# Gated attention and top-2 experts on one core: seam and first attention bodies re-ordered, and matmuls with unused results added on TensorE

**Trace summary.** The page is one execution under the profiler, slowest core; times in us unless marked ns, Lnnn a source line. Parts: engine busy times, 40 slices in busy tenths (PEclk is TensorE's granted clock), DMA queues, the critical chain, the costliest instruction groups (busy, mean ns, idle before and its releaser), DMA issues.

```text
span 509.8 us, 12091 instructions
## 1 busy us (share of the span) xinstructions
PE 429.9 (84%) x3150; PEld 382.3 (75%) x3151; DVE 290.4 (57%) x672; ACT 251.3 (49%) x501; POOL 214.7 (42%) x257
## 2 busy tenths in 40 slices
PE   3988889997998730299997899989979999999970
PEld 2768888887887620178887799978969999999970
DVE  2822685866788464456567544575865554445540
ACT  2545757755774550064574344645643444444430
POOL 1201354476676443405524354445345444444321
PEclk9997669987999985599999999999999999999996
DMA  8702232854316405155415822244212222222210
GB/s 257 227 9 81 84 123 84 291 93 75 125 44 204 127 7 161 32 177 154 85 33 156 236 42 41 41 116 111 41 22 44 38 41 41 41 41 41 31 23 11
DMA packets 44367, 46.29 MB, mean 91 GB/s; under 512 B 16705, under 2 KB 38849, under 8 KB 44209
## 3 DMA queue, kind: packets, MB, share of 16 engines
q1 hardware_dynamic: 30576, 27.27, 18.8%
q0 software_dynamic: 8512, 10.26, 12.2%
q10 hardware_dynamic: 5248, 8.39, 5.0%
HBM read 36.24 MB, written 9.73 MB: 90 GB/s over the span
## 4 chain that ended last, share of the span: by engine, by line
PE 71%; DVE 6%; DMA 6%; issue 5%; ACT 4%; ACTq 2%; POOL 1%; another core or an unknown queue 1%; DVEq 1%; POOLq 0%; SPq 0%
PE ps L792 20%; PE ps L772 17%; PE ps L636 10%; PE ps L781 6%; PE ps L612 6%; DMA meta_tab<-meta,slot_i 3%; PE ps L587 2%; PE ps L597 2%; DMA pairs<-in_L_ffn_ew_dram 2%; DVE w2l L924 1%; PE ps L761 1%; ACT d_sb L1199 1%; PE ps L562 1%; PE ps L647 1%
## 5 line engine op out<-in xcount | busy, mean ns | idle before, releaser
L435 POOL TENSOR_TENSOR spare<-half 128x1 f32<-128x1 f32 x100 | 40.8, 408 | 180.8 <-ACT pairs L1339 125.3
L792 PE MATMUL ps<-w2h,hTh 128*128 x312 | 90.9, 291 | 13.7 <-DVE hTl L1135 13.7
L792 PE MATMUL ps<-w2l,hTh 128*128 x312 | 88.2, 283 | 0.0
L792 PE MATMUL ps<-w2h,hTl 128*128 x312 | 88.1, 282 | 0.0
L1449 POOL DMA_INDIRECT out_dram<-pairs,meta_s x39 | 63.7, 1633 | 25.9 <-POOL spare L435 21.0
L792 PEld LDWEIGHTS ps<-w2h,hTh 128*128 128x128 f32 x312 | 59.1, 190 | 16.6 <-issue 16.6
L1339 ACT ACTIVATE pairs<-pairs,meta_s 128x256 f32<-128x256 f32 x39 | 19.9, 510 | 93.3 <-DVE pairs L1141 72.8
L792 PEld LDWEIGHTS ps<-w2l,hTh 128*128 128x128 f32 x312 | 58.6, 188 | 0.0
L792 PEld LDWEIGHTS ps<-w2h,hTl 128*128 128x128 f32 x312 | 58.6, 188 | 0.0
L1326 ACT ACTIVATE pairs<-ps 128x1024 f32<-128x1024 f32 x39 | 40.0, 1025 | 37.2 <-PE ps L772 20.2
L1126 DVE TENSOR_TENSOR pairs<-ps,b 128x512 f32<-128x512 f32 x78 | 50.2, 685 | 13.4 <-PE ps L781 13.4
(11 more groups left out here) (168 smaller groups left out, 841.9 us busy)
## 6 DMA issues: line engine op xcount, KB each, us to landing
pairs<-in_L_ffn_ew_dram SPq DMA_DIRECT2D x8, 1024.0 KB
pairs<-in_L_ffn_ew_dram ACTq DMA_DIRECT2D x8, 1024.0 KB
m_bc<-m_dram SPq DMA_DIRECT2D x14, 512.0 KB
pairs<-in_ctx_dram SPq DMA_DIRECT2D x8, 256.0 KB, 5.6
pairs<-in_x_dram SPq DMA_DIRECT2D x8, 256.0 KB, 6.0
out_dram<-xr SPq DMA_DIRECT2D x8, 256.0 KB
xf_tab<-xf SPq DMA_DIRECT2D x8, 256.0 KB
hbuf<-in_L_ffn_rw_dram SPq DMA_DIRECT2D x1, 1024.0 KB
```

Source lines behind the costliest of these rows:

```text
L435: step.inc(pool.tensor_tensor(spare[:], half[:, 0:1], half[:, 0:1], ALU.add))
L792: ins = pe.matmul(YP, t[:, m, :], w[:, bass.ds(place_of(code), 1), m, :].rearrange("p a n -> p (a n)"), start=first, stop=last)
```

**Old kernel.**

- Time before, median of 3 runs: 508.5 us (507.75 to 509.29)
- The profiled execution's own time: 511.67 us
- Its span in the trace: 509.8 us
- Mean granted TensorE clock: 0.924
- Busy: TensorE, VectorE, ScalarE, GpSimd: 84%, 57%, 49%, 42%

**Computes.**

```python
def _L0_xattn_ref(q, k, v, igate_w, igate_b, fgate_w, fgate_b, norm_w):
    # 8 heads of 32; the result is layer-normed by head and times norm_w
    gate_in = jnp.concatenate([q, k, v], axis=-1)
    ig = jnp.transpose(gate_in @ igate_w.T + igate_b, (0, 2, 1))
    fg = jnp.transpose(gate_in @ fgate_w.T + fgate_b, (0, 2, 1))
...
    log_f_cum = jnp.cumsum(jax.nn.log_sigmoid(fg), axis=-1)
    log_fg_mat = log_f_cum[:, :, :, None] - log_f_cum[:, :, None, :]
    log_D = jnp.where(ltr, log_fg_mat + ig[:, :, None, :], -jnp.inf)
    max_log_D = jnp.max(log_D, axis=-1, keepdims=True)
    D = jnp.exp(log_D - max_log_D)
    qk = jnp.einsum('bhsd,bhtd->bhst', qh, kh) / jnp.sqrt(jnp.float32(dh))
    C = qk * D
    normalizer = jnp.maximum(jnp.abs(jnp.sum(C, axis=-1, keepdims=True)), jnp.exp(-max_log_D))
    h = jnp.einsum('bhst,bhtd->bhsd', C / (normalizer + EPS_BACKEND), vh)
...

def _L0_ffn_ref(x, rw1, rb1, rw2, rb2, ew1, eb1, ew2, eb2):
    B, T, C, E, K, CAP, H = (8, 512, 256, 8, 2, 1024, 1024)
    logits = jax.nn.relu(x @ rw1 + rb1) @ rw2 + rb2
    vals, ids = jax.lax.top_k(logits, K)
    probs = jax.nn.softmax(vals, axis=-1)
...
    pos = jnp.cumsum(m, axis=0) - 1          # place of a token in its expert's list
...
    h = jax.nn.relu(jnp.einsum('enc,ech->enh', disp, ew1) + eb1[:, None, :])
    eo = jnp.einsum('enh,ehc->enc', h, ew2) + eb2[:, None, :]
    y = eo[ids_f, pos_c] * (probs_f * keep)[:, None]
    return y.reshape(Bx, Tx, K, Cx).sum(axis=2)

x = x + jnp.tanh(g_xattn[0]) * _L0_xattn_ref(_layernorm(x, axis=-1), ctx_1024, ctx_1024, ...)
x = x + jnp.tanh(g_ffn[0]) * _L0_ffn_ref(_layernorm(x, axis=-1), ...)
```

**Modification.**

- `slot_i` and `meta` get two buffers, and the semaphore `slots_sent` becomes two, so that VectorE waits for the sends of the pair two back instead of those of the pair before.
- Loads of raw expert weights count on one semaphore for each of the two matrices. Expert 2's first matrix is loaded once `w1l` of expert 0 is there; its second one is loaded after the row numbers for the second gather have been asked for.
- The prefix sums of pairs 5 to 7 come one body earlier on TensorE. The rest of expert 0's first matrix (`rest_of_w1(0, 0)`) goes ahead of the shares of pair 6 on VectorE; ScalarE splits its second matrix one body later, and VectorE makes the rest of it after the tile schedule.
- The split of the router's weights moves from body 1 to before the bodies, on both engines. The copies of the values of pairs 4 to 7 by ScalarE move behind the decay of the next pair.
- TensorE runs 28 matmuls of 512 bf16 columns in bodies 0, 1 and 2 (8, then 6 and 8, then 6), and 56 more in the seam behind the count of tokens: 40 of 512 columns in bf16, and 16 of 128 or 256 columns on the split weights. Nothing reads their results.

```diff
 BODIES = PAIRS + LAG
+IDLE_MM = 40
+IDLE_MM_R = 16
...
         slot = sb("slot", [P, 2, 2])
-        slot_i = sb("slot_i", [P, 4], I32)
-        meta = sb("meta", [P, 4, 2], I32)
+        slot_i = sb("slot_i", [P, 2, 4], I32)
+        meta = sb("meta", [P, 2, 4, 2], I32)
...
         tables_init = sem("tables_init")
-        raw_in = sem("raw_in")
+        raw_in = [sem(f"raw_in{part}") for part in range(2)]
         b2_in = sem("b2_in")
...
         slots_ready = sem("slots_ready")
-        slots_sent = sem("slots_sent")
+        slots_sent = [sem(f"slots_sent{q}") for q in range(2)]
         cnt_done = sem("cnt_done")
...
-        def load_weights(eng, e, place):
-
-            if not (isinstance(e, int) and e == 0):
-                eng.wait_ge(raw_in, 32 * e)
-            for part, src in ((0, ew1), (1, ew2)):
+        def load_weights(eng, e, place, parts=(0, 1)):
+
+            for part in parts:
+                if not (isinstance(e, int) and e == 0):
+                    eng.wait_ge(raw_in[part], 16 * e)
+                src, n = ((ew1, KC), (ew2, KH))[part]
                 rows = w_raw[:, bass.ds(place, 1), part, :].rearrange("p a n -> p (a n)")
-                n = (KC, KH)[part]
                 eng.dma_start(rows.rearrange("p (k n) -> p k n", k=n),
-                              src[bass.ds(e, 1), :, :].rearrange("a (k p) n -> p (a k) n", p=P)).then_inc(raw_in, 16)
+                              src[bass.ds(e, 1), :, :].rearrange("a (k p) n -> p (a k) n", p=P)).then_inc(raw_in[part], 16)
...
             sp.wait_ge(w1l_ready, 1)
-            sp.wait_ge(w2l_ready, 1)
-            load_weights(sp, 2, 0)
-
-            sp.wait_ge(slots_sent, 16 * 4 * PAIRS)
+            load_weights(sp, 2, 0, (0,))
+
+            for q in range(2):
+                sp.wait_ge(slots_sent[q], 16 * 4 * PAIRS // 2)
             sp.dma_start(meta_g[:, 0, :], meta_tab[0:P, :]).then_inc(metag_in[0], 16)
...
             for_gather(1, 1, 0)
+            sp.wait_ge(w2l_ready, 1)
+            load_weights(sp, 2, 0, (1,))
             tile_body(0, False)
...
+            def busy_array(n):
+
+                pe.wait_ge(fm_ready, 1)
+                for q in range(n):
+                    pe.matmul(ps[:, 5, :].rearrange("p (a n) -> p a n", a=2), tri[:, 1, :],
+                              tri[:].rearrange("p a n -> p (a n)").unsqueeze(1).broadcast_to([P, 2, 2 * P]),
+                              start=True, stop=True)
+
             def body(j):
...
                 hidden(j - 3, 4)
-                if has(j - 4):
+                if has(j - 4) and j <= PAIRS:
                     prefix(j - 4)
...
                     scores(j, 1)
+                if j in (1, 2):
+                    busy_array(6)
                 if has(j - 3):
...
                     center_v(5 + 2 * j)
-                hidden(j - 2, 0, 1, 2, 3)
+                    busy_array(8)
+                hidden(j - 2, 0, 1, 2)
+                if has(j - 3) and j >= PAIRS:
+                    prefix(j - 3)
+                hidden(j - 2, 3)
...
             pe.matmul(CNT, tri[:, 1, :], before[:, 0, :], start=True, stop=True).then_inc(cnt_done, 1)
+            for q in range(IDLE_MM):
+                pe.matmul(ps[:, 6, :].rearrange("p (a n) -> p a n", a=2), tri[:, 1, :],
+                          tri[:].rearrange("p a n -> p (a n)").unsqueeze(1).broadcast_to([P, 2, 2 * P]),
+                          start=True, stop=True)
+            pe.wait_ge(w1h_ready, 1)
+            for q in range(IDLE_MM_R):
+                n = P if q % 8 < 4 else 2 * P
+                pe.matmul(ps[:, 6, 0:n], w1h[:, 0, 0, q % 8 * P:q % 8 * P + P], w1h[:, 0, 1, 0:n], start=True, stop=True)
...
                 link(ve.scalar_tensor_tensor(slot[:], mif[:], float(CAP), pos[:], ALU.mult, ALU.add))
-                reached(ve, slots_sent, 64 * p)
-                link(ve.tensor_tensor(slot_i[:].rearrange("p (b k) -> p b k", b=2), slot[:], over[:], ALU.add))
-                link(ve.tensor_copy(meta[:].rearrange("p (b k) a -> p b k a", b=2)[:, :, :, 0],
+                reached(ve, slots_sent[p % 2], 64 * (p // 2))
+                link(ve.tensor_tensor(slot_i[:, p % 2, :].rearrange("p (b k) -> p b k", b=2), slot[:], over[:], ALU.add))
+                link(ve.tensor_copy(meta[:, p % 2, :, :].rearrange("p (b k) a -> p b k a", b=2)[:, :, :, 0],
                                     tok_sb[:, 2 * p:2 * p + 2].unsqueeze(2).broadcast_to([P, 2, 2])))
-                link(ve.tensor_scalar(meta[:].bitcast(F32)[:, :, 1:2].rearrange("p (b k) a -> p b (k a)", b=2),
+                link(ve.tensor_scalar(meta[:].bitcast(F32)[:, p % 2, :, 1:2].rearrange("p (b k) a -> p b (k a)", b=2),
                                       pr[:], tg[:, 1:2], None, ALU.mult))
...
                     ve.wait_ge(nme_ready, 1)
-                    rest_of_rw1()
                 if has(j - 2):
...
                     res_var(j - 1)
+                if j == PAIRS + 1:
+                    rest_of_w1(0, 0)
                 if has(j - 3):
                     shares(j - 3)
-                if j == PAIRS + 1:
-                    rest_of_w1(0, 0)
-                if j == PAIRS + 2:
-                    rest_of_w2(0, 0)
...
             gate_curves()
+            rest_of_rw1()
             for j in range(BODIES):
...
+            rest_of_w2(0, 0)
             ve.wait_ge(b2_in, 16)
...
-                if part == 0:
-                    act.wait_ge(raw_in, 32 * (e + 1))
+                act.wait_ge(raw_in[part], 16 * (e + 1))
                 w, ready = ((w1h, w1h_ready), (w2h, w2h_ready))[part]
...
                     decay(j, 0)
-                if j == 1:
-                    split_rw1()
+                if j in (1, 2):
+                    copy_v(2 + 2 * j)
+                    copy_v(3 + 2 * j)
                 relus(j - 3, 4, 5)
...
                     square_o(j, 0)
-                if j < 2:
-                    copy_v(4 + 2 * j)
-                    copy_v(5 + 2 * j)
                 relus(j - 2, 2, 3)
...
                     split_off(0, 0, 0)
-                if j == PAIRS + 1:
+                if j == PAIRS + 2:
                     split_off(1, 0, 0)
...
             copy_v(3)
+            split_rw1()
             decay(0, 0)
...
                     pool.indirect_dma_start(
-                        meta_tab, bass.IndirectOffsetOnAxis(slot_i[:].bitcast(U32)[:, q:q + 1], 0),
-                        meta[:, q, :], None, bounds_check=SLOTS - 1, oob_is_err=False).then_inc(slots_sent, 16)
+                        meta_tab, bass.IndirectOffsetOnAxis(slot_i[:].bitcast(U32)[:, p % 2, q:q + 1], 0),
+                        meta[:, p % 2, q, :], None, bounds_check=SLOTS - 1, oob_is_err=False).then_inc(slots_sent[p % 2], 16)
...
-            pool.wait_ge(slots_sent, 16 * 4 * (NB // 2))
+            for q in range(2):
+                pool.wait_ge(slots_sent[q], 16 * 4 * PAIRS // 2)
             pool.wait_ge(rows_out, 32 * PAIRS)
...
             def gather(i, u, j):
```

**Estimate beforehand.** Behind the seam it took the 39 tiles as bound by TensorE at full clock, so an earlier first gathered tile shortens the whole. Its terms, -9.5 - 1.5 + 1 - 4 = -14, gave 494.5 us, between 488 and 502.

**After the run.** The kernel now needs 2.0% less time.

The changed kernel takes 499.71 us (median of 10 runs, 495.50 to 502.21), the kernel before 509.74 us beside it (median of 10 runs, 506.19 to 515.39). The ratio is 0.9796 with a 95% interval of 0.9756 to 0.9837: about 10 us less. Slower executions at a lower clock count in the medians but not in the ratios, so that a ratio can differ from the quotient of two medians, and the profiled execution without the unused matmuls in the seam was such a one, so that only its seam is read. The profiled execution after took 500.4 us with a span of 498.5 us.

What follows compares the result with a forecast made beforehand.

Steps and rivals of the forecast that it cites:

- The slots land 9 to 10 us earlier: Seam: the last landing of slots and the gather come 9 to 10 us earlier; 9.5 us in the sum.
- the rest of w1: Seam: 2.20 us of work that stood ahead of pair 6's place moves into idle time.
- the rest of w2: Seam: work of about 2.20 us leaves the path of pair 7.
- the wait alone isn't worth its whole 6.75 us: Seam: VectorE's 6.75 us wait goes, but GpSimd must still finish pair 6's sends before starting pair 7's.
- Expert 2's second matrix lands beside the gather: Seam: the matrix's load now lands beside the gather, which costs 1 us.
- The unused matmuls of the seam end about when the tile arrives and keep the clock up: End of the seam: with the clock up, the first layer saves about 1.5 us.
- what leaves ScalarE's path: First bodies: value copies (0.66 us twice, with their waits) and the 1.90 us split leave ScalarE's path, perhaps 4 us gained.
- 4 for the clock: First bodies: TensorE, at clock 0.50 from 70 to 74 us, may reach full clock some 8 us sooner, worth 4 us.
- 4 lost to the 28 matmuls: First bodies: the 28 unused matmuls cost about 7 us, partly in idle time, say 4 us.
- What is gained in the first bodies stays gained: First bodies to the end: their net 4 us counts whole in the sum; lasting is assumed, not stated.
- The rival: Bodies and seam: clock stays at half, 28 matmuls add 11 us, 56 delay the first tile by 7; 511 us; slower 0.04.

**Why the prediction was right in direction and too large in size.**

**The main cause of the gain is the second buffer of `slot_i` and `meta`.** Before, VectorE could not write the slots of pair 7 until the four indirect writes of pair 6 had landed, and waited 6.75 us for that, on the path to the first tile. With the second buffer alone added to the kernel before, the ratio was 0.9824 (0.9738 to 0.9911), and the seam, from the logits of pair 7 to the first gathered tile on TensorE, fell from 27.8 to 22.5 us. With the whole change it fell to 21.6 us and the ratio was 0.9796 (0.9756 to 0.9837). With the whole change except the second buffer the seam took 27.0 us and the ratio was 0.9946 (0.9904 to 0.9988).

In the two traces the spans differ by 11.3 us: 6.1 in the seam, 1.3 in the bodies, 0.9 ahead of them and 2.9 behind the seam, the last within what kernels of like code spread over there (293.2 to 299.6 us). So the stretches that the change touches account for some 8 us of the forecast 14; that the medians show 10 may be luck of that last stretch.

The forecast was 494.5 us in a range of 488 to 502, a gain of 14; measured were 499.7 us and a gain of 10. Direction and range held; the sum was too large. By its terms:

- *The slots land 9 to 10 us earlier, as the wait, the rest of w1 and the rest of w2 leave the path; the wait alone isn't worth its whole 6.75 us.* Right, and in its parts as far as they were measured. From the logits of pair 7 to the last slot's landing it took 22.1 us before and 12.7 changed, 9.4 less. The second buffer alone brought 5.4 us of that (16.7 us were left), and the moved work and loads without it 4.0 us (18.1 us were left). What the moved work costs behind the landing was priced too low, at 1 us against 3.3. From the landing to the first transposes it took 5.7 us before, 5.8 with the second buffer alone, and 8.9 both in the changed kernel and in the one with the moved work and one buffer. So the moved work nets 0.8 us in the seam and the second buffer 5.3 to 5.4.
- *Expert 2's second matrix lands beside the gather: 1 us lost.* Right in kind, too small. The gather took 2.87 us before and 5.22 changed, 2.35 lost. With the load put behind the second gather it took 2.90 us, which shows the cause. The Trainium skill, in DMA: Bandwidth & Descriptors, section Queues, rings and completion order, says that each DMA engine takes turns between the queues that have work, a packet at a time; these two gathers agree with that. Another 0.9 us had no term in the forecast: the gather was asked for that much later after its row numbers, behind an instruction of GpSimd that took 1.56 us instead of 0.19 while VectorE worked on a rest that the new order had brought to this place. That VectorE held it up is likely, but no run shows it alone.
- *The unused matmuls of the seam end about when the tile arrives and keep the clock up: 1.5 us saved in the first layer, the twelve matmuls of the first tile.* This step failed. They took 13.2 us and ended by 200 us, the tile came at 204.3, and the clock had gone to half at about 202. Before the change the first layer took 4.62 us; in the changed kernel it took 4.44 us with them, 4.41 us without them, and 5.48 us in the run where the gather came only 2 us behind them. Over all traces it took 4.44 to 5.50 us with them and 4.41 to 4.78 us without. They saved nothing.
- *The first bodies: 4 us for what leaves ScalarE's path, 4 for the clock, 4 lost to the 28 matmuls.* The first was too small. The re-ordering without the 28 matmuls took the stretch from the scores of pair 0 to those of pair 3 from 33.8 us to 27.5 and 28.0 us (two kernels), so it is worth about 6. The other two, which cancel in the forecast, can't be told apart by the runs; together they came to between 1.1 us gained and 4.2 us lost. With the 28 matmuls the stretch took 31.7, 26.9 and 28.5 us, in the changed kernel and in two whose code is the same up to there: the granted clock was higher, 0.84 to 1.00 against 0.75 and 0.76, but the work was done hardly sooner or later than without them. The changed kernel's own trace is the slowest of the three, and gained only 2.1 us here.
- *What is gained in the first bodies stays gained.* The prediction assumed this without saying so. Over all bodies, from the scores of pair 0 to the logits of pair 7, the order before took 140.8 and 142.7 us, the new order with the 28 matmuls 139.6, 138.3 and 139.4, and the new order without them 136.1 and 132.5. The changed kernel's trace kept 1.3 us of the forecast 4. Behind a stall that all the traces have, TensorE ran at half clock for 13.4 to 13.6 us in the three with the 28, for 9.8 and 2.6 us in the two without, and for 6.8 us before the change. So most of what the new order gains in the bodies is missing in the traces with the 28.

The rival, that the clock stays down and the matmuls only add work, named the right weak point and the wrong outcome: the unused matmuls do not pay, but the second buffer outweighs them. (Its 511 us is also not what its terms add up to: 508.5 - 9.5 + 1 - 4 + 11 + 7 = 514.) Without all 84 the ratio was 0.9726 (0.9681 to 0.9772), against 0.9796 (0.9756 to 0.9837) with them. The intervals overlap slightly, so the runs show no gain from them, and a cost, 0.7% by the two ratios, is likely but not settled. Why the half-clock stretch is longer with them also stays open; only its length was seen, in one trace of each kernel.

**What to carry to other kernels.**

When a producer waits for its own earlier stores to land, price a second buffer by nearly the whole wait: here 6.75 us of waiting gave 5.3 us. Work moved off the path counts only when its new place has been checked too: here it brought the last stores 4 us forward and lost 3.2 of these just behind them. Bulk loads moved out of one latency-bound hand-over are likely to meet the next one, so look where the load lands and not only where it leaves. Judge filler matmuls by when the real work is done, over the whole stage and in a run without them, and not by the granted clock: in the first bodies they raised it from 0.75 to between 0.84 and 1.00, and the work there took 26.9 to 31.7 us against 27.5 and 28.0 without them.

**What the runs showed of the hardware.**

TensorE can stay at half clock while it has work without a break. In the changed kernel it stood idle from 108.0 to 111.5 us behind ScalarE's stall, and its clock fell to 0.50 in that time. From 111.5 to 123.4 us it was busy nearly throughout and was granted 0.50 all the while. Without the unused matmuls ahead of it the same stretch was as short as 2.6 us. The Trainium skill, in TensorE: Matmul & The Clock Gate, Part 1, says that the default state is the throttled one and that activity releases it. This stretch does not agree: the work from 111.5 to 123.4 us went by before the clock rose, and the measurement decides.

A gather of 128 rows of 1 KB took 2.87 to 2.90 us in the three traces in which no weights were loaded beside it, and 4.51 to 5.61 us in the five traces where a weight matrix of 1 MB was asked for just ahead of it.
